# Node-row jobs and the edge network moved between the tiles of the counting stage, and one TensorE signal per group in the layer-0 sums

## What was changed

The row jobs and the edge network leave the preparation stage and are issued between the tiles of the counting stage: one row job in two tiles, one edge group in four. Their buffers and the counting stage's broadcast rows now lie in `XS`. The counting loop, which was a hardware loop over groups, is written out. The moved functions do what those of the same names did before, with single PSUM banks in place of pairs; `normal_rows` is cut in two halves. In the preparation stage VectorE's edge records follow directly on the degree gathers, and GpSimd gathers ten groups of `x[dst]` (`AHEAD` is 10), then those that wait for the edge records, then the rest. In the layer-0 sums TensorE signals once per group for messages, own rows and the products of two groups earlier, in place of three signals, and the later steps move back by one group.

```diff
+            ends = (XR + 2 * XA) * GD
+            hb, sbr = (XS[0:r, at:at + 2 * GE].rearrange("p (b q) -> p b q", b=2)
+                       for r, at in ((HP, ends), (P, ends + 2 * GE)))
             oht = tmp("oht", [HP, 2, 2, U * P], bf16)
...
+            ea = XS[:, NT * D - NT * ED:NT * D]
+            eat, hid = tmp("eat", [ED, GE]), tmp("hid", [D + 1, GE])
+            xt = [tmp(f"row_xt{k}", [D + 2, U * NP_]) for k in range(2)]
+            X, A, B = ([XS[0:NP_, k * GD:(k + 1) * GD] for k in range(at, at + n)]
+                       for at, n in ((0, XR), (XR, XA), (XR + XA, XA)))
+            stat, mv = tmp("row_stat", [NP_, U * 6]), tmp("row_mv", [NP_, U * 2])
...
-            def steps(eng, body):
-
-                body(0, 0)
-                with eng.Fori(0, (NI - 3) // 2) as k:
-                    body(k * 2 + 1, 1)
-                    body(k * 2 + 2, 0)
-                body(NI - 2, 1)
-                body(NI - 1, 0)
...
+                    nc.gpsimd.tensor_sub(fine[t % 2][:, :], snap[t % 2][:, :], coarse[t % 2][:, :]).then_inc(split, 1)
+                    g = t // U
+                    if t % U == 0 and g >= RG:
+                        pool.wait_ge(self.fills(g), self.full(g - RG))
                     nc.gpsimd.indirect_dma_start(
-                        out=self.T[:, t * D:(t + 1) * D], out_offset=None, in_=self.i["x"],
+                        out=T[:, t * D:(t + 1) * D], out_offset=None, in_=i["x"],
...
+                    if k % 2 == 0 and n < NI - 1:
+                        if n:
+                            sp.wait_ge(nears, n * U)
+                        load(n + 1)
+                    if k + 3 < JN:
+                        load_x(k + 3)
+                    if 0 <= k - 5 < JN:
+                        store_rows(k - 5)
...
+                for k in range(LAST):
+                    for t in (2 * k, 2 * k + 1):
+                        if t < NT:
+                            pairs(t)
+                            if t + 1 < NT:
+                                digits(t + 1)
+                        if 0 <= t - 2 < NT:
+                            tiles_before(t - 2)
+                        if t % U == 2 and t // U + 1 < NI:
+                            high_digits(t // U + 1)
+                        if t % 2 == 0:
+                            if 0 <= k - 2 < JN:
+                                rows(k - 2)
+                        else:
+                            if 0 <= k - 3 < JN:
+                                scale_rows(k - 3)
+                            if k % 2 and 0 <= (k - 3) // 2 < NI:
+                                gate((k - 3) // 2)
+                dve.wait_ge(fars, NT)
...
+                def mult_rows(n):
+                    pe.wait_ge(R["copied"], n + 1)
+                    if n:
+                        pe.wait_ge(R["added"], n)
+                    for u in range(U):
+                        last = nc.tensor.matmul(row_out[0:NP_, u * D:(u + 1) * D], xt[n % 2][:, u * NP_:(u + 1) * NP_],
+                                                self.wa[:, :], start=True, stop=True)
+                    last.then_inc(R["product"], 1)
...
+                for k in range(LAST):
+                    n = k // 2
+                    for t in (2 * k, 2 * k + 1):
+                        if t < NT:
+                            count(t)
+                        if 0 <= t - 1 < NT:
+                            lookup(t - 1)
+                        if t % U == 0 and 0 <= n - 1 < NI:
+                            weigh(n - 1)
+                        if t % U == 1 and n < NI:
+                            if n == 0:
+                                pe.wait_ge(R["ea"], 32)
+                            turn_edges(n)
+                        if t % U == 3 and n < NI:
+                            hide(n)
+                        if t % 2 == 0:
+                            if k < JN:
+                                turn_rows(k)
+                        elif 0 <= k - 1 < JN:
+                            mult_rows(k - 1)
...
+                def normal_rows(n, half):
+                    if half == 0:
+                        act.wait_ge(R["scaled"], n + 1)
+                        if n >= XA:
+                            act.wait_ge(astored[n % XA], 32 * (n // XA))
+                    x, k = X[n % XR], n % SK
+                    for u in range(half * U // 2, (half + 1) * U // 2):
+                        c = slice(u * D, (u + 1) * D)
+                        a_.activation(A[n % XA][:, c], x[:, c], ACT.Identity, bias=of[k][:, u:u + 1],
+                                      scale=sc[k][:, u:u + 1])
+                        last = a_.activation(B[n % XA][:, c], x[:, c], ACT.Identity, bias=of[k][:, U + u:U + u + 1],
+                                             scale=sc[k][:, U + u:U + u + 1])
+                    if half:
+                        last.then_inc(R["normed"], 1)
...
+                for k in range(LAST):
+                    n = k // 2
+                    for t in (2 * k, 2 * k + 1):
+                        if t < NT:
+                            snapshot(t)
+                        if t % U == 0 and 0 <= n - 1 < NI:
+                            rectify(n - 1)
+                        if t % U == 2 and n < NI:
+                            copy_edges(n)
+                        if t % 2 == 0:
+                            if 0 <= k - 4 < JN:
+                                normal_rows(k - 4, 0)
+                        else:
+                            if k < JN:
+                                lift_rows(k)
+                            if 0 <= k - 2 < JN:
+                                root_rows(k - 2)
+                            if 0 <= k - 4 < JN:
+                                normal_rows(k - 4, 1)
+        self.groups += NGP
         self.node_records()
...
-            GATE = 3
-            clear = range(-(-(2 * MF + 9) * NT // GD), (NT * D - NT * ED) // GD)
-            own_order = list(clear) + [g for g in range(NGP) if g not in clear]
+            clear = range(-(-(2 * MF + 9) * NT // GD), NGP)
+            own_order = list(clear[:AHEAD]) + [g for g in range(NGP) if g not in clear] + list(clear[AHEAD:])
...
                         if k == 2 and g == 0:
                             pool.wait_ge(S["made"], 1)
-                            pool.wait_ge(S["turned"], NI)
...
-                    last.then_inc(S["aproduct"], 1)
-
...
-                pe.wait_ge(S["const"], 3)
-                for k in range(JN + 4):
-                    if k == 0:
-                        pe.wait_ge(S["ea"], 32)
-                    n = k // 2
-                    if k % 2 == 0:
-                        if n < NI:
-                            turn_edges(n)
-                        if 0 <= n - 1 < NI:
-                            hide(n - 1)
-                        if 0 <= n - 2 < NI:
-                            weigh(n - 2)
-                    if k < JN:
-                        turn_rows(k)
-                    if 0 <= k - 1 < JN:
-                        mult_rows(k - 1)
-                pe.wait_ge(S["jadded"], JN)
-                pe.wait_ge(S["gated"], NI)
-                for g in range(NGP + 1):
+                    return last
+
+                pe.wait_ge(S["const"], 2)
+                for g in range(NGP + 2):
+                    if g >= 2:
+                        last = mult_sums(g - 2)
                     if g < NGP:
                         turn_messages(g)
-                        turn_own(g)
-                    if g:
-                        mult_sums(g - 1)
+                        last = turn_own(g)
+                    last.then_inc(S["stepped"], 1)
...
-                for g in range(NGP + 3):
+                for g in range(NGP + 4):
                     if g < NGP:
                         lift_own(g)
-                    if 0 <= g - 2 < NGP:
-                        root(g - 2, P, "x2", S["astats"], S["arooted"])
                     if 0 <= g - 3 < NGP:
-                        normal_sums(g - 3)
+                        root(g - 3, P, "x2", S["astats"], S["arooted"])
+                    if 0 <= g - 4 < NGP:
+                        normal_sums(g - 4)
...
                 def scan(g):
-                    dve.wait_ge(S["mturned"], g + 1)
+                    dve.wait_ge(S["stepped"], g + 1)
                     dve.wait_ge(masked[g % MR], 16 * (g // MR + 1))
                     if g:
                         dve.wait_ge(S["scanned"], g)
-                    if g >= 2:
-                        dve.wait_ge(S["aproduct"], g - 1)
                     v.tensor_tensor_scan(out=at_[g % 2][:, :], data0=masks[g % MR][:, :], data1=self.bank[g % 2][0:D, :],
                                          initial=at_[(g - 1) % 2][:, GE - 1:GE] if g else 0.0, op0=ALU.mult, op1=ALU.add
                                          ).then_inc(S["scanned"], 1)
 
                 def sums(g):
-                    dve.wait_ge(S["aproduct"], g + 1)
...
```

(239 more changed lines are left out.)

255 lines of the change are left out of this document (49 added, 206 removed).

## The computation

```python
def _layernorm(x, axis=-1, eps=1e-05): ...          # (x - mean) / sqrt(var + eps)

def _L0_gnn_ref(x, edge_index, edge_attr, W1, b1, W2, b2, Ws, bs, Wn, bn):
    src, dst = (edge_index[0], edge_index[1])
    h = jax.nn.relu(edge_attr @ W1.T + b1)           # 25000 x 17 -> 96
    w = h @ W2.T + b2
    msg = w * x[src]
    agg = jax.ops.segment_sum(msg, dst, num_segments=x.shape[0])
    return jax.nn.relu(x @ Ws.T + bs + agg @ Wn.T + bn)

x = _layernorm(x + _L0_gnn_ref(...))     # layer 0
x = _layernorm(x + _L1_gnn_ref(x, edge_index))    # 10 propagation steps
x = _layernorm(x + _L2_gnn_ref(x, edge_index))    # 16 smoothing steps
x = _layernorm(x + _L3_gnn_ref(...))     # two graph convolutions
```

## Where the time went without the edit

| | before |
|---|---|
| median of 3 runs | 10,301.23 us (10,290.33 to 10,307.48) |
| the profiled execution, its own time | 10,321.97 us |
| its span in the trace | 10,320.3 us |
| busy: PE, PEld, DVE, ACT, POOL | 4442.1, 3333.3, 4729.4, 3797.0, 7316.8 us |
| counting stage, first GpSimd subtraction to last gather | 75.0 to 623.8 us |
| preparation stage, GpSimd's first gather to its last scatter | 657.1 to 1755.5 us |
| last ScalarE instruction of the layer-0 sums | ends 1693.8 us |

### Its profile

How to read it: one execution, slowest core, us unless ns; L and a number is a source line. 1 busy time by engine, 2 the same in 40 slices (tenths; PEclk the granted TensorE clock), 3 DMA queues, 4 the chain that set the end, 5 groups by cost and what they waited for, 6 DMA issues and landing times. The chain is left out here.

```text
span 10320.3 us, 88179 instructions
## 1 busy us (share of the span) xinstructions
PE 4442.1 (43%) x18774; PEld 3333.3 (32%) x18774; DVE 4729.4 (46%) x11607; ACT 3797.0 (37%) x11417; POOL 7316.8 (71%) x7464
## 2 busy tenths in 40 slices
PE   4557764444444444420444444444444432223543
PEld 2335564322222222320233333333333321112543
DVE  7963353333333334660455555444444443344354
ACT  3446653422222222284433333333333331144333
POOL 5767746777777777767667777777777777775377
PEclk7655555555555555555555555555555555555555
DMA  3223333333333333341333333333333333322211
GB/s 49 59 68 86 105 90 57 100 100 98 98 97 98 98 98 99 96 126 44 89 102 101 104 103 103 107 106 105 107 105 105 106 101 86 83 76 63 64 49 38
DMA packets 791320, 919.85 MB, mean 89 GB/s; under 512 B 258979, under 2 KB 676541, under 8 KB 790749
## 3 DMA queue, kind: packets, MB, share of 16 engines
q1 hardware_dynamic: 558638, 591.29, 18.5%
q0 software_dynamic: 232064, 323.36, 14.7%
q10 hardware_dynamic: 144, 0.10, 0.0%
HBM read 533.07 MB, written 388.06 MB: 89 GB/s over the span
## 5 line engine op out<-in xcount | busy, mean ns | idle before, releaser
L1624 POOL DMA_INDIRECT l_g<-tab,l x4704 | 4616.8, 981 | 1618.6 <-issue 1427.1
L1824 DVE TENSOR_TENSOR_SCAN l_w<-l_m,l_w,bank 96x512 f32<-96x512 bf16 x1248 | 1592.1, 1276 | 3275.4 <-PE bank L1650 3245.7
L1650 PE MATMUL bank<-ident,l_g 128*96 128x128 f32 x5096 | 1345.1, 417 | 3513.0 <-DMA l_g<-tab,l 2874.5
L1650 PEld LDWEIGHTS bank<-ident,l_g 128*96 128x96 f32 x5096 | 846.9, 188 | 4119.1 <-DMA l_g<-tab,l 3225.6
L1724 ACT ACTIVATE l_o<-l_o,coef_d 128x96 f32<-128x96 f32 x2940 | 857.0, 362 | 2629.2 <-DVE l_o L1852 2629.2
L1661 PE MATMUL bank<-ident,l_w 96*128 96x96 f32 x5096 | 1061.7, 361 | 308.9 <-DVE l_w L1824 308.8
L1661 PEld LDWEIGHTS bank<-ident,l_w 96*128 96x128 f32 x5096 | 943.2, 228 | 355.4 <-DVE l_w L1824 343.8
L1720 ACT ACTIVATE l_o<-bank,coef_s 128x96 f32<-128x96 f32 x1764 | 456.0, 342 | 1391.7 <-PE bank L1650 1387.0
L278 PE MATMUL bank<-tail_up,v 96*96 96x500 f32 (+1 forms) x298 | 296.3, 1098 | 362.8 <-DVE tail_up L269 362.8
L1860 DVE TENSOR_TENSOR T<-l_o,XS 128x384 f32<-128x384 f32 x735 | 402.3, 547 | 10.7 <-ACT l_o L1724 10.7
L1852 DVE TENSOR_TENSOR l_o<-bank,T 128x384 f32<-128x384 f32 x735 | 387.5, 529 | 2.0
(11 more groups left out here) (292 smaller groups left out, 10514.5 us busy)
## 6 DMA issues: line engine op xcount, KB each, us to landing
tab<-l_o SPq DMA_DIRECT2D x1176, 192.0 KB, 2.2
l_g<-tab,l POOLq DMA_INDIRECT x4704
l_m<-mask_d SPq DMA_DIRECT2D x784, 96.0 KB, 2.6
l_m<-mask_s SPq DMA_DIRECT2D x490, 96.0 KB, 2.7
x3t<-XS SPq DMA_DIRECT2D x98, 192.0 KB
prep_x<-in_x_dram SPq DMA_DIRECT2D x100, 187.5 KB
x1t<-prep_a SPq DMA_DIRECT2D x100, 187.5 KB
x3d<-prep_b SPq DMA_DIRECT2D x100, 187.5 KB
```

Source lines behind the costliest of these rows:

```text
L1624: nc.gpsimd.indirect_dma_start(out=tile(G[q % RG], t), out_offset=None, in_=tables[0:table_at + (2 - p % 2) * TR, :] if p else first, in_o ...
L1650: last = nc.tensor.transpose(a_bank(q)[0:D, u:GE:U], G[q % RG][:, u * D:(u + 1) * D], self.ident[:, :])
L1824: v.tensor_tensor_scan(out=W[q % RW][:, :], data0=masks[q % RM][:, :], data1=a_bank(q)[0:D, :], initial=W[(q - 1) % RW][:, GE - 1:GE] if q ...
```

## Timing with the edit

Run time went up by 0.96%.

The changed kernel takes 10,397.43 us against 10,296.03 us, each the median of six runs (three of those of before are the ones in the table above): 1.0096 of the kernel before, 95% interval 1.0083 to 1.0109, some 101 us more. The two traces place 77 us of it: the span grows from 10,320.3 to 10,397.1 us. The profiled execution of before was itself 26 us above its median, and what that consists of no trace shows.

The account below looks back on a forecast made before the run. It took the counting stage to be bound by the largest of three nearly full queues, TensorE's: plus 301 us there, minus 112 of GpSimd's idle, so plus 189, giving 10,490 us, between 10,370 and 10,600.

Parts of the forecast that it names:

- Taking the row jobs out of the preparation frees 112 us of GpSimd's idle time: Preparation stage: edge records start once GpSimd's degree gathers land, near 1,150 us, so its 112.55 us idle goes: minus 112 us.
- The new signalling in the layer-0 sums is worth nothing: Layer-0 sums: they stay hidden behind GpSimd's remaining transfers, so their new signalling was given nothing.
- The same work must pass through the counting stage, at the pace of the largest of three nearly full queues: Counting stage, 549 us before: three in-order queues waiting on one another do no better than the largest, give or take clock.
- The largest is TensorE, 824 us, so the stage takes 850 us, plus 301: Counting stage: TensorE needs 0.59 x 549 + 0.71 x 704 = 824 us; stage taken as 850 us, plus 301.
- VectorE's busy time, 796 us, was counted as work: Counting stage with the moved work: VectorE needs 545 + 251 = 796 us, from its recorded busy shares.
- The strongest way to the other side: Counting stage: row jobs fill VectorE's held-up stretches, TensorE's clock rises; ends after some 620 us, kernel about 10,260; faster 0.09.

## Afterwards

### Why the prediction was right in direction, and too high

The kernel became slower by 101 us, 0.96%, because the row jobs, moved between the counting tiles, stretch a stage whose VectorE queue was full already: it took 713 us in place of 549. With the row jobs put back and only the edge network left there it took 555 us. The preparation behind it starts 192 us later with the change. In exchange it lost only the 111 us that GpSimd used to stand idle. The time lies within the expected 10,370 to 10,600 us, near the lower end; the point, 10,490, was 93 us too high, mostly through one term: put at 301 us, it measured 192.

- *Taking the row jobs out of the preparation frees 112 us of GpSimd's idle time.* Right: GpSimd's way from its first gather to its last scatter shrank from 1,097 to 986 us, and it no longer waits for the edge records.
- *The new signalling in the layer-0 sums is worth nothing.* Nothing in the traces speaks against it: the sums ended at 1,660 us, 176 us before GpSimd's last scatter ended, and at 1,694 against 1,755 us before. It was not run alone.
- *The same work must pass through the counting stage, at the pace of the largest of three nearly full queues.* Right in that several full queues hold each other, but they were VectorE's and ScalarE's. With half of the row jobs' normalisations left out (127 us of ScalarE's busy time) the stage shrank by 28 us; with GpSimd's subtraction cut to 8 of 512 columns, which frees VectorE, by 44 us; with both by 109 us. Each queue hid what the other gave up.
- *The largest is TensorE, 824 us, so the stage takes 850 us, plus 301.* This is the step that failed, a term of the wrong size and of the wrong engine: the stage grew by 164 us, with 23 us more from the last tile to the next stage and 5 us at its start, 192 in all. In its 713 us VectorE was busy 648, ScalarE 628 and TensorE only 590 us. TensorE's busy time had been added up at the granted clocks of two stages in which it was busy 59% and 71% of the time, 0.67 and 0.52 of full speed. In the steady part of the stage after the clock was 0.80, and the same sum scaled by the clocks, (324 x 0.67 + 500 x 0.52) / 0.80, is some 596 us, an estimate. TensorE also waited there, 64 of 400 us for ScalarE's snapshots. With half of its lookups left out the stage stayed at 713 us.
- *VectorE's busy time, 796 us, was counted as work.* It was not all work, and the prediction had said so of one record. With the subtraction cut in the kernel before, the counting stage took 312 us in place of 549: 237 us were GpSimd's subtraction in VectorE's way. The cut takes 231 us off VectorE's recorded time in the stage of the kernel before (542 to 311 us) and 98 off that of the changed kernel (648 to 550): over half of the hold-up was filled by the new work. That is most of why VectorE had 648 us there and not 796. In the changed kernel the cut is worth 44 us, because ScalarE's queue hides much of the rest; where half of the normalisations are gone already it is worth 81 us (685.1 to 604.0).
- *The strongest way to the other side, the held-up stretches filled and counting done after 620 us.* Half of it happened. The stretches were filled in good part and the clock rose, but ScalarE's queue, 361 of 400 us busy, was full too: only with half of its normalisations gone, and the subtraction cut to 8 columns, did the stage come down to 604 us and the kernel to 10,285 us.

Of the 101 us the traces place 77. The other 24 come from the choice of executions: the profiled one of the kernel before was 26 us over its median, that of the kernel after 2 us. What those 26 us consist of stays open.

The Trainium skill, "SBUF — State Buffer", section "Who interferes with whom", says that VectorE shares a pair of ports with GpSimd, and that a VectorE instruction in a two-port mode contends with GpSimd: the first to issue has the pair for its whole instruction, and the other is blocked. By the same section of the Trainium skill, a VectorE instruction with two inputs in SBUF contends with a GpSimd instruction that reads SBUF, and one with at most one SBUF input outside those modes does not. The traces agree: the comparison of pairs, with two inputs in SBUF, took 788 ns on average in the kernel before and 346 ns with the small subtraction, while the sum of one PSUM and one SBUF input took 550 ns in the stage with the full subtraction and 555 ns where none runs. One group seems not to fit: the pick of the counts, `junk_f`, also with one input in PSUM, fell from 565 to 417 ns with the small subtraction. But 27 of its 28 long records in the kernel before (over 0.6 us, 80 to 620 us) end together with a held comparison of pairs that had started behind them, and its other records there average 413 ns.

### What to carry to other kernels

A busy share is not work: before filling a stage or sparing it, take away the suspected holder (here one GpSimd subtraction, worth 237 of 549 us) and see what is left. Work moved out of a stage is repaid only by the idle time on the path there, 111 us here, and is paid for in the stage that takes it, 192 us here. When two queues are within a few per cent of each other, relieving either one shows little (28 and 44 us) and relieving both shows more (109 us).

### What the runs showed of the hardware

GpSimd's subtraction of 98x512 elements, 1.2 us, held VectorE up for about its whole length at most tiles of the kernel before: during 167 of the 193 subtractions from 80 to 620 us, no VectorE instruction ended for 1.15 us or more, and the cut to 8 columns took (548.9 - 311.7) / 196 = 1.21 us per tile off the stage. The held instruction was recorded as busy the whole time, so that VectorE looked 99% busy in a stage of 549 us with some 311 us of work. Batch-norm statistics (248 ns against 247) and the row jobs' sums with one input in PSUM (550 against 555) kept their durations beside it.

TensorE's mean granted clock over the counting stage was 0.66 before, 0.79 with the edge network alone between the tiles, and 0.79 with the row jobs as well; with the small subtraction it was 0.87 in the changed kernel and 0.95 in the kernel before. Its two levels are 1.2 and 2.4 GHz, so these are mixtures. Busy time went with the clock: the same products of the counting stage kept TensorE busy 323 us at 0.66 and 227 us at 0.95, and 323 x 0.66 / 0.95 is 224. A sum of busy times from stretches at a lower clock therefore came out too high: 824 us for TensorE, where 590 were measured.
